# Router logits in two halves of 64 tokens, two PSUM banks swapped, and four row transfers of GpSimd spread over a step

**Profile.** The page is one execution under the profiler, slowest core; times in us unless marked ns, Lnnn a source line. Parts: engine busy times, 40 slices in busy tenths (PEclk is TensorE's granted clock), DMA queues, the critical chain, the costliest instruction groups (busy, mean ns, idle before and its releaser), DMA issues.

```text
span 1185.4 us, 39334 instructions
## 1 busy us (share of the span) xinstructions
PE 1122.7 (95%) x13332; PEld 959.8 (81%) x13332; DVE 903.4 (76%) x3167; ACT 720.7 (61%) x1565; POOL 545.5 (46%) x699
## 2 busy tenths in 40 slices
PE   6899999999985999999999799999999989999998
PEld 4787787777762899999999477777777768999997
DVE  3778888887977444554553699999999969988886
ACT  3777777787740555555555477777777744444443
POOL 2113555555677343434344766666666421232230
PEclk6999999999986899999999799999999998999999
DMA  6223311111112333333333222122222100000000
GB/s 197 68 81 91 92 56 55 56 55 54 51 43 81 91 96 90 97 95 95 92 90 87 53 48 49 47 47 47 50 50 50 24 2 10 27 18 21 23 18 27
DMA packets 116776, 71.82 MB, mean 61 GB/s; under 512 B 51736, under 2 KB 105240, under 8 KB 116632
## 3 DMA queue, kind: packets, MB, share of 16 engines
q1 hardware_dynamic: 108440, 53.13, 16.6%
q0 software_dynamic: 8192, 16.79, 4.8%
HBM read 45.88 MB, written 22.94 MB: 58 GB/s over the span
## 4 chain that ended last, share of the span: by engine, by line
PE 76%; DVE 8%; issue 7%; ACT 3%; SPq 3%; POOL 1%; DMA 1%; DVEq 0%; POOLq 0%; ACTq 0%
PE ps_m L1719 11%; PE ps_p L1491 8%; PE ps_m L1503 8%; PE ps_s L1453 5%; PE ps_p L1605 5%; PE ps_m L1605 5%; PE ps_s L1705 3%; PE ps_s L1463 3%; PE ps_s L1707 3%; PE ps_s L1706 3%; PE ps_s L1593 3%; PE ps_s L1595 3%; PE ps_s L1594 3%; DVE mx L969 2%; PE ps_s L1515 2%
## 5 line engine op out<-in xcount | busy, mean ns | idle before, releaser
L969 DVE TENSOR_REDUCE mx<-ps_s 128x8 f32<-128x512 f32 x256 | 168.7, 679 | 35.1 <-PE ps_s L1453 35.1
L1503 PEld LDWEIGHTS ps_m<-Vbd,PT 128*64 128x64 f32 x4096 | 137.5, 137 | 50.6 <-issue 42.2
L708 ACT ACTIVATE PT<-ps_p 128x512 f32<-128x512 f32 x256 | 153.5, 599 | 29.6 <-PE ps_p L1491 27.8
L1503 PE MATMUL ps_m<-Vbd,PT 128*64 128x18 f32 x4096 | 159.5, 213 | 0.3 <-ACT PT L708 0.2
L1491 PE MATMUL ps_p<-cst,Pr 128*128 128x128 f32 x1024 | 157.8, 284 | 0.4 <-DVE orow L1232 0.4
L785 ACT ACTIVATE Kbd<-ps_s,c 128x512 f32<-128x512 f32 x128 | 87.7, 687 | 114.3 <-PE ps_s L1595 114.0
L571 POOL TENSOR_TENSOR spare<-spare 1x1 f32<-1x1 f32 x99 | 21.1, 213 | 287.3 <-DVE b1s L1315 147.7
L647 POOL DMA_INDIRECT w1a<-louts,gi x128 | 128.3, 1003 | 38.6 <-issue 29.5
L1719 PE MATMUL ps_m<-xn3T 128*128 128x128 f32 x1136 | 138.2, 275 | 0.0
L1719 PEld LDWEIGHTS ps_m<-xn3T 128*128 128x128 f32 x1136 | 132.8, 192 | 0.0
L850 ACT ACTIVATE xn3T<-ps_s,b1s 128x256 f32<-128x256 f32 x284 | 111.6, 475 | 25.9 <-PE ps_s L1707 25.9
(11 more groups left out here) (219 smaller groups left out, 2715.8 us busy)
## 6 DMA issues: line engine op xcount, KB each, us to landing
xn3T<-lists SPq DMA_DIRECT2D x71, 128.0 KB, 2.1
louts<-xn3T SPq DMA_DIRECT2D x71, 128.0 KB, 1.9
ctxg<-in_ctxT SPq DMA_DIRECT2D x32, 256.0 KB
Kbd<-in_ctxT SPq DMA_DIRECT2D x512, 8.0 KB
out<-x SPq DMA_DIRECT2D x16, 256.0 KB, 2.3
w1a<-in_L_ffn_W SPq DMA_DIRECT2D x8, 256.0 KB, 3.3
w2a<-in_L_ffn_W SPq DMA_DIRECT2D x8, 256.0 KB, 3.8
Pr<-in_ctxT SPq DMA_DIRECT2D x16, 128.0 KB, 2.5
```

What stands on the lines that cost most here:

```text
L708: return nc.scalar.activation(dst, src, ACT.Copy)
L969: V.tensor_reduce(mx[g.par][:, q, :], per_key(ps_s[:, q, :]), AX, ALU.max).then_inc(max_done, 1)
L1503: ins = mm((bank7, bank6)[pr][S * b:S * b + S, VW * j:VW * (j + 1)], PT[c][:, P * i + S * b:P * i + S * b + S], Vbd[g.par][:, 2 * pr + b, ...
```

**Timings so far.**

| what | before |
|---|---|
| median of three runs | 1187.09 us |
| the profiled execution: its time, its span | 1187.44 us, 1185.4 us |
| TensorE busy | 1122.7 us, 95% of the span |
| VectorE busy | 903.4 us, 76% |
| ScalarE busy | 720.7 us, 61% |
| GpSimd busy | 545.5 us, 46% |
| mean granted TensorE clock | 0.964 of full speed |
| start of one group's scores to the next, layer 0 (181.99 and 192.18 us) | 10.19 us |
| start of one group's less_maximum to the next, layer 1 (861.62 and 870.89 us) | 9.27 us |
| ScalarE idle ahead of its exponentials from PSUM, waiting for less_maximum (L738) | 86.1 us in 128 |
| layer 1, chain that ended last: logits (L1556, 4 records) | 0.39 us |
| layer 1, same chain: a quarter of probabilities by values (L1503, 16 records of 64 stationary columns) | 0.58 us |

**Reference program.**

```python
x = x + tanh(g_xattn[0]) * L0_xattn(layernorm(x), ctx, ctx)     # softmax(q k / sqrt(8)) v, then Wo
n = layernorm(x)
logits = n @ router_w.T                                         # (tokens, 8)
top_p, top_i = top_k(softmax(logits), 2)                        # routing: two experts of a token
x = x + tanh(g_ffn[0]) * sum_e w_e * (gelu(n @ W1[e] + b1[e]) @ W2[e] + b2[e])
x = x + tanh(g_xattn[1]) * L1_xattn(ctx, ctx, layernorm(x), mask)
n = layernorm(x)
logits = n @ gate_w + gate_b                                    # (tokens, 4)
h = relu(n @ dp_w1 + dp_b1)                                     # (tokens, 64), sets how many experts a token takes
x = x + tanh(g_ffn[1]) * sum_e w_e * (relu(n @ ew1[e] + eb1[e]) @ ew2[e] + eb2[e])
```

**Modification.**

1. In `logits`, each tile of 128 tokens is multiplied in two matmuls of 64 tokens, into the lower and upper 64 partitions, in place of one matmul of 128.
2. Keys and queries go to bank 0 of `ps_s` and logits to bank 1, the other way round than before. Keys and queries then wait for the subtraction of bank 0 alone; the scores wait for that of bank 1. The expert stage of layer 1 rotates its banks by one more.
3. GpSimd's four indirect DMAs of a step are issued at four points. Layer 0: behind the inverse deviations; when the first bank of the next group's scores is done; when that group's second maximum is done; when its `mxl` is done. Layer 1: two behind the inverse deviations, one at the first bank of scores, one at the second maximum. In layer 1 the copy of the places goes ahead of them.

```diff
-        lg_bank, kq_bank, rk_bank, v_bank = (ps_s[:, i, :] for i in range(4))
+        kq_bank, lg_bank, rk_bank, v_bank = (ps_s[:, i, :] for i in range(4))
...
+            def rows_moved(g, quarter):
+
+                if g.layer == 1:
+                    if g.plus(4).real():
+                        gather(g.plus(4), quarter // 2, quarter % 2)
+                elif g.k in LAST_ROWS:
+                    rows = [(k, slot, t) for k, *slots in LAST_ROWS[g.k] for slot in slots for t in range(2)]
+                    n = len(rows)
+                    for k, slot, t in rows[n * quarter // 4:n * (quarter + 1) // 4]:
+                        scatter(Group(0, k, 0), slot, t)
+                elif g.plus(-8).real():
+                    scatter(g.plus(-8), quarter // 2, quarter % 2)
...
                 if have(-2) or have(2):
                     inverse_deviations(g)
+                if g.layer == 1 and have(4):
+                    places_of(g.plus(4))
+                rows_moved(g, 0)
+                if g.layer == 1:
+                    rows_moved(g, 1)
+                if have(1) and (have(4) or g.layer == 0):
+                    pool.wait_ge(s_done, g.plus(1).count(4, 1))
                 if g.layer == 0:
-                    if g.k in LAST_ROWS:
-                        for k, *slots in LAST_ROWS[g.k]:
-                            scatter(Group(0, k, 0), slots)
-                    elif have(-8):
-                        scatter(g.plus(-8), (0, 1))
+                    rows_moved(g, 1)
                 else:
-                    if have(4):
-                        gather(g.plus(4))
+                    rows_moved(g, 2)
+                if have(1) and (have(4) or g.layer == 0):
+                    pool.wait_ge(max_done, g.plus(1).count(4, 2))
+                if g.layer == 0:
+                    rows_moved(g, 2)
+                    if have(1):
+                        pool.wait_ge(low_done, g.plus(1).count(1, 1))
+                rows_moved(g, 3)
...
+                wait(pe, sub_done, g.count(2, 0))          # in scores
                 pe.wait_ge(kq_ready, g.count(1, 1))
...
-                wait(pe, sub_done, g.count(2, 0))
+                wait(pe, sub_done, g.count(2, -1))         # in keys_queries
...
             def logits(g):
-                scores_read(pe, g.plus(3), 0)
+                scores_read(pe, g.plus(3), 1)
...
                 for t in range(2):
-                    ins = mm(lg_bank[:, n * t:n * t + n], xn2T[g.par][:, P * t:P * t + P], w[:, :], start=True, stop=True)
+                    for r in range(2):
+                        ins = mm(lg_bank[S * r:S * r + S, n * t:n * t + n], xn2T[g.par][:, P * t + S * r:P * t + S * r + S],
+                                 w[:, :], start=True, stop=True)
                 ins.then_inc(lg_done, 1)
```

More of the change, by code:

```diff
@@ L598, in rows_plus_constant, with scatter @@
                                         ALU.add).then_inc(xc_ready, 1)
[L600 to L614, removed]
+            def scatter(g, slot, t):
+                if (slot, t) == (0, 0):
+                    pool.wait_ge(pos_ready, g.block(1))
+                    pool.wait_ge(xn2_ready, g.count(2, 2))
+                if g.in_main():
+                    i = 2 * (g.k % RB) + t
+                    where = pos[g.k // RB % 2][:, slot, i:i + 1]
+                else:
+                    i = t if g.alone() else 2 * g.par + t
+                    where = pos_end[:, g.block(0) - MAIN // RB, slot, i:i + 1]
+                nc.gpsimd.indirect_dma_start(lists, bass.IndirectOffsetOnAxis(ap=where, axis=0),
+                                             xn2r[:, g.k % STEPS, t, :], None).then_inc(scattered[g.k % STEPS], 16)
             def split(src, high, low, out_sem, number, spot=0):
@@ L632, in split_chunk, with places_of, gather @@
                 split(xn3T[:, sl(at(u, k, CH), CH)], xh[k], xl[k], x_split, at(u, k, 2, 1), 2 + k)
-            def gather(g):
-                i = g.par
+            def places_of(g):
                 wait(pool, comb_done, g.at(2, -2))
-                carry(lambda: touch(2), g.at())
-                nc.gpsimd.tensor_copy(gi[i][:, :].rearrange("p (s t) -> p s t", s=2),
+                nc.gpsimd.tensor_copy(gi[g.par][:, :].rearrange("p (s t) -> p s t", s=2),
                                       place[:, :, sl(g.at(2), 2)]).then_inc(gi_ready, 1)
[L642 to L649, removed]
+            def gather(g, slot, t):
+                c = 2 * slot + t
+                if c == 0:
+                    pool.wait_ge(gi_ready, g.at(1, 1))
+                nc.gpsimd.indirect_dma_start(ysb[g.par][:, slot, t, :], None, louts,
+                                             bass.IndirectOffsetOnAxis(ap=gi[g.par][:, c:c + 1], axis=0)
+                                             ).then_inc(gathered[g.par], 16)
+            def rows_moved(g, quarter):
[9 more added lines that the diff above has]
+                    scatter(g.plus(-8), quarter // 2, quarter % 2)
             def step(g):
@@ L784, in relu @@
                     act.wait_ge(h1_done, u * 8 + (2 * k + f + 1))
-                    nc.scalar.activation(hD[k % 2][:, f, :], ps_s[:, (2 * k + f + 1) % 4, :], ACT.Relu,
+                    nc.scalar.activation(hD[k % 2][:, f, :], ps_s[:, (2 * k + f + 2) % 4, :], ACT.Relu,
                                          bias=c1[:, (k % 4) * FB1 + f:(k % 4) * FB1 + f + 1]).then_inc(relu_done, 1)
@@ L1592, in hidden1 @@
                     w = slice(F1 * e + P * f, F1 * e + P * f + P)
-                    mm(ps_s[:, (n + 1) % 4, :], v1h[:, w], xh[c % 2], start=True, stop=False)
-                    mm(ps_s[:, (n + 1) % 4, :], v1h[:, w], xl[c % 2], start=False, stop=False)
-                    mm(ps_s[:, (n + 1) % 4, :], v1l[:, w], xh[c % 2], start=False, stop=True).then_inc(h1_done, 1)
+                    mm(ps_s[:, (n + 2) % 4, :], v1h[:, w], xh[c % 2], start=True, stop=False)
+                    mm(ps_s[:, (n + 2) % 4, :], v1h[:, w], xl[c % 2], start=False, stop=False)
+                    mm(ps_s[:, (n + 2) % 4, :], v1l[:, w], xh[c % 2], start=False, stop=True).then_inc(h1_done, 1)
             def rows1(u, k):
```

**Outcome.** Run time stayed within half a per cent, down by 0.47%.

The kernel with the change takes 1181.06 us (median of 20 runs, 1177.52 to 1187.53) against 1187.11 us before (20 runs): a ratio of 0.9953, with a 95% interval of 0.9939 to 0.9966. That is 6.05 us by the medians. The profiled execution has a span of 1179.9 us at a mean granted TensorE clock of 0.965 (before 1185.4 us at 0.964).

What follows compares the result with a forecast made beforehand. Layer 0 was taken as bound by a loop through TensorE and ScalarE, layer 1 by TensorE. Savings of about 1 us in layer 0 and about 2 us in layer 1 were said to give 1184.5 us, range 1175 to 1192.

Steps and rivals of the forecast that it cites:

- about 1 us in layer 0: Layer 0: 32 steps at 0 to 0.1 us saved each, about 1 us in all.
- 2 us in layer 1: Layer 1, where TensorE is the chain all through: 32 steps at 0.06 us saved, about 2 us.
- The wrong step: Layer 1 logits: from 0.39 us to about 0.31, with 8 records of 64 stationary columns at about 36 ns each.
- in layer 0 a faster TensorE brings almost nothing: Layer 0 scores: TensorE arrives some 0.6 us early and waits for ScalarE's copy of the values.
- The up to 0.1 us a step: Layer 0, between ScalarE's copy of the values and the scores: only up to 0.1 of the 0.15 us lag gained.
- The 0.42 us wait ahead of the keys: Layer 0, TensorE ahead of keys and queries: the 0.42 us wait for the second subtraction is saved.
- the high part of the maxima (`mxh`) takes 0.17 us: VectorE's mxh waited for GpSimd and took 0.44 us; with the scatters moved it should take 0.17 us.
- the third scatter would hold the low part up by 0.3 us: VectorE's mxl 0.3 us later beside the third scatter, undoing the gain at mxh; less_maximum some 0.05 us later.
- The way in which the time would have ended slower: mxl held up, less_maximum 0.25 us later in layer 0, later gathers in layer 1: about 1197 us; slower by over 0.5%: 0.17.

**Why the forecast had the direction and under half of the size.**

The forecast was 1184.5 us, 2.6 us less than before: about 1 us in layer 0 and 2 us in layer 1, which taken from 1187.09 us would be 1184.1 us. Measured were 1181.06 us, 6.05 us less (ratio 0.9953, interval 0.9939 to 0.9966).

The main cause of the measured gain is the router logits in two halves of 64 tokens, acting in layer 1, where TensorE is busy almost all the time (258.9 of the 260 us from 690 to 950 us). With that edit alone the kernel took 1181.36 us, 4.8 us less than the 1186.12 us of the kernel before beside it (ratio 0.9942, interval 0.9921 to 0.9962). An undisturbed step of layer 1 went from 9.27 to 9.12 us, all of it between the start of keys and queries and the start of the scores (2.52 to 2.36 us).

1. The wrong step was the price of this. The forecast took the logits' 0.39 us of the chain that ended last, priced eight records of 64 stationary columns at about 36 ns each, and booked 0.06 us a step, 2 us in all. Its own working gives more: eight at 36 ns are 0.29 us, 0.10 us less than 0.39, so about 3 us in 32 steps. Measured were 0.16 us a step, 5 us in 32. Of this, 0.11 us lie between the start of keys and queries and the next quarter of probabilities by values (1.03 to 0.92 us), and 0.05 us between that and the scores (1.49 to 1.44 us). The mechanism was right, but the gain was read off the row of the logits alone, and not off the distance between their neighbours. In the weight loads, the kernel before needs 0.63 us for the logits, and those of the next quarter start 0.06 us behind. With this edit alone the loads of the logits start behind a pause of 0.33 us, as they change from 128 to 64 stationary columns, but take 0.32 us, and those of the next quarter follow with no pause. The Trainium skill, "TensorEngine Tiling (Array Packing)", section "Key Properties", says that a change of tiling mode drains TensorE and that different tiles can load and multiply at the same time. The pause of 0.33 us and its place, at the change, agree with that. Which of the narrower loads and the earlier place of the change saves the time, the runs do not tell.
2. Right: in layer 0 a faster TensorE brings almost nothing, because the scores wait for ScalarE's copy of the values. TensorE's busy time fell and its wait ahead of the scores rose from none to 0.76 us in an ordinary step; the step stayed at 10.10 to 10.09 us. Every fourth step of layer 0 also routes a block of tokens to its experts, so four steps make a cycle: with the logits alone four cycles took 163.50 us (before 163.54). The up to 0.1 us a step that the forecast hoped to gain from the lag between ScalarE's copy and the scores did not come: the lag was 0.15 us and is 0.15 us. The whole change does gain 0.40 us in four cycles, 0.8 us in 32 steps and near the forecast's 1 us for layer 0, but by GpSimd's part (points 4 and 5): that this term came out near is luck. The forecast had read a step of 10.19 us, which is the one behind a routing step, as the ordinary one. The 0.42 us wait ahead of the keys, which the change takes away, bought nothing there: with the banks swapped alone a cycle took 40.87 us (before 40.88).
3. Missed: the bank swap works in layer 1. In five steps there a gather held up the low part of the maxima (`mxl`), which took 0.78 to 0.79 us in place of 0.16; the last subtraction came late, keys and queries waited for it, and the steps took 9.48 to 9.50 us. With the banks swapped alone five steps had such a low part too, and all took 9.27 or 9.28 us; 28 steps fell from 261.75 to 259.66 us, and the kernel took 1184.62 us (ratio 0.9987, interval 0.9971 to 1.0003, not told from no gain). With the whole change the four steps with such a low part took 9.11 or 9.12 us. Eight others took 9.24 to 9.39 us, each with a high part of 0.34 to 0.36 us or a low part of 0.66 to 0.67 us, so some hold-ups still go with longer steps.
4. Right: with the scatters moved, the high part of the maxima (`mxh`) takes 0.17 us (it was 0.44). Wrong: that the third scatter would hold the low part up by 0.3 us in layer 0. It took 0.16 us in the middle of a scatter. Nor would either have moved less_maximum, the matmuls that subtract the maxima, in a step of layer 0: from 150 to 310 us they start 3.78 to 3.80 us behind the scores in every kernel, with the high part at 0.58 us or at 0.17 us. What the shorter high part does shorten is VectorE's work, and so the routing step, which waits for VectorE. The way in which the time would have ended slower, at about 1197 us, rested on the held low part and on later gathers in layer 1, and did not come: with GpSimd's transfers moved alone, 28 steps of layer 1 took 261.27 us (before 261.75).
5. GpSimd's transfers moved alone: 1186.19 us, ratio 0.9993, interval 0.9976 to 1.0009. They save 0.26 us in a cycle of four steps of layer 0 (40.88 to 40.62 us), which over some seven cycles is 1.8 us, and lose about 1 us in the step with eight scatters at the end (10.50 to 11.58 us), which the forecast did not see.

The three parts alone, by the medians: 4.8 us and 1.5 us gained, 0.1 us lost, 6.2 us in all, against 6.05 us for the whole change.

The whole change has a cycle of layer 0 at 40.76 us, 0.14 us more than with GpSimd's part alone. That goes with the bank swap: the scores of the routing step start 0.36 us behind VectorE's reading of the ranks in place of 0.22 us, and so they do with the banks swapped alone. The swap adds a wait to those that the scores make; that this wait is the cause is not shown.

**What to carry to other kernels.**

Price an instruction on the bounding engine by the distance between its two neighbours in the timeline, not by its own row: what changes in the shape of the operand is also paid or saved where the next instruction begins. On an engine that waits further on, the same saving only lengthens the wait, so ask for each stage which engine idles before the step closes. And look at several steps before calling one ordinary: here a quarter of them carried other work, and a wait that cost nothing in the common step cost 0.2 us in the disturbed ones. A wait moved to another place is not free either: the one that left the keys came back ahead of the scores.

**What the runs showed of the hardware that was not expected.**

- Whether VectorE is held up by GpSimd's indirect DMA depends on where in the DMA instruction it starts, and on the instruction. The high part (a cast in SBUF) that started 0.67 us into a scatter ended 0.15 us behind its end (0.44 us in place of 0.17); one that started 0.28 us into another, at 338.22 us in the kernel before, took 0.17 us. The low part (two inputs in SBUF) that started 0.45 us into a scatter took 0.16 us. Beside a gather it did both: in layer 1 of the kernel before, seven that started 0.32 us or more into one ended 0.16 to 0.18 us behind the gather's end (the longest at 0.79 us), and 19 that started 0.11 to 0.33 us into one took 0.16 to 0.17 us. The Trainium skill, "SBUF — State Buffer", section "Who interferes with whom", says that a cast in a two-port mode contends with GpSimd, that a tensor_tensor with both inputs in SBUF contends with GpSimd's reads, and that whichever comes first has the shared ports for its whole instruction while the other blocks fully. It also infers that writing DMA descriptors needs the write side of these ports, which a tensor_tensor leaves alone. The trace agrees with the first part for the cast at 0.44 us and not for the one at 338.22 us. The low parts at 0.16 to 0.17 us agree with the inference; the seven held up beside a gather do not.
- Issued at once, eight scatters of a step keep GpSimd busy for about 10 us (one starts every 1.26 us), as long as the step itself, so a wait of 1.24 us between them came out 0.9 us later in the step.
